# High and low parts placed by 32 direct transfers a sample, and exponentials of sample 1 on ScalarE

**Trace summary.** One profiled execution on the slowest core, in us unless ns is written; L12 is line 12 of the kernel. 1 busy time (PEld: TensorE's weight loads), 2 busy tenths in 40 slices (PEclk: granted clock), 3 DMA queues, 4 the chain that ended last, 5 costly groups with the idle time before them and its releaser, 6 DMA issues.

```text
span 650.0 us, 15018 instructions
## 1 busy us (share of the span) xinstructions
PE 635.3 (98%) x5774; PEld 404.6 (62%) x5774; DVE 534.0 (82%) x1071; ACT 554.6 (85%) x565; POOL 400.2 (62%) x389
## 2 busy tenths in 40 slices
PE   6989998999999999999999999999999999999998
PEld 4656565566666666666666666666666666655665
DVE  2789886888889898898988889898898989978444
ACT  2578886898898889889889898888988888999994
POOL 2246674566757566675766766666675666566673
PEclk9999998999999999999999999999999999999999
DMA  8687696969779594976949598694968759394940
GB/s 231 187 210 186 169 212 163 222 186 220 184 168 219 141 223 135 225 199 145 236 136 223 145 212 212 137 223 137 227 172 186 161 140 211 91 227 106 226 84 33
DMA packets 40465, 116.22 MB, mean 179 GB/s; under 512 B 6090, under 2 KB 27210, under 8 KB 36170
## 3 DMA queue, kind: packets, MB, share of 16 engines
q1 hardware_dynamic: 40010, 115.00, 74.4%
q10 hardware_dynamic: 384, 0.26, 0.2%
HBM read 100.30 MB, written 14.42 MB: 176 GB/s over the span
## 4 chain that ended last, share of the span: by engine, by line
PE 85%; DMA 4%; ACT 4%; DVE 3%; SPq 3%; issue 1%; ACTq 1%; DVEq 0%
PE psum L973 34%; PE psum L982 33%; PE psum L901 5%; PE psum L933 5%; ACT hid L562 2%; PE psum L870 2%; PE psum L915 2%; PE psum L879 2%; DMA wb<-route_scratch 2%; DVE wout L763 1%; PE psum L892 1%; SPq L317 1%; SPq L314 1%; DMA route_scratch<-routeT 1%; DMA hid<-in_w 1%
## 5 line engine op out<-in xcount | busy, mean ns | idle before, releaser
L562 ACT ACTIVATE hid<-psum,b_s 128x1024 f32<-128x1024 f32 x512 | 530.9, 1120 | 64.3 <-PE psum L973 64.3
L475 POOL TENSOR_TENSOR total<-total,wout 128x512 f32<-128x512 f32 x190 | 247.6, 1303 | 146.1 <-DVE wout L763 132.4
L973 PE MATMUL psum<-parts,w_s 128*128 128x512 f32 x1024 | 287.2, 418 | 5.9 <-DVE wout L763 2.2
L763 DVE SCALAR_TENSOR_TENSOR wout<-psum,b_s,wb 128x256 f32<-128x256 f32 x512 | 220.7, 478 | 73.4 <-PE psum L982 69.2
L982 PE MATMUL psum<-hid,w_s 128*32 128x256 f32 x4096 | 248.9, 384 | 0.3 <-ACT hid L562 0.3
L973 PEld LDWEIGHTS psum<-parts,w_s 128*128 128x128 f32 x1024 | 182.8, 188 | 62.8 <-ACT hid L562 19.1
L982 PEld LDWEIGHTS psum<-hid,w_s 128*32 128x32 f32 x4096 | 120.8, 110 | 114.2 <-ACT hid L562 45.5
L470 POOL TENSOR_TENSOR total<-wout 128x512 f32<-128x512 f32 x32 | 41.2, 1287 | 45.3 <-DVE wout L763 45.3
L457 POOL TENSOR_TENSOR lo<-hT,hi 128x256 fp32r<-128x256 f32 x32 | 23.1, 743 | 32.3 <-ACT hi L536 22.7
L901 PE MATMUL psum<-ynT,wm_s 128*128 128x256 f32 x128 | 36.7, 412 | 0.5 <-ACT ynT L525 0.5
L933 PE MATMUL psum<-wo_s,mixT 128*128 128x256 f32 x120 | 33.9, 405 | 0.0
(11 more groups left out here) (64 smaller groups left out, 412.0 us busy)
## 6 DMA issues: line engine op xcount, KB each, us to landing
wb<-route_scratch SPq DMA_DIRECT2D x116, 512.0 KB, 8.8
parts<-parts_scratch SPq DMA_DIRECT2D x62, 256.0 KB, 6.3
xT<-in_xt SPq DMA_DIRECT2D x16, 256.0 KB, 12.7
pf<-in_prof SPq DMA_DIRECT2D x16, 256.0 KB, 11.4
xin<-in_x SPq DMA_DIRECT2D x16, 256.0 KB, 12.8
parts_scratch<-hi SPq DMA_DIRECT2D x31, 128.0 KB
parts_scratch<-lo SPq DMA_DIRECT2D x31, 128.0 KB
out_rows<-fin SPq DMA_DIRECT2D x15, 256.0 KB, 5.2
```

The costliest lines, as they stand in the source:

```text
L475: nc.gpsimd.tensor_tensor(total[:], total[:], wout[:, g, h * HALF:(h + 1) * HALF], ALU.add).then_inc(summed, 1)
L562: nc.scalar.activation(hid[k % 2][:, j], hidden_banks(n), ACT.Gelu, bias=b1_s[:, e:e + 1]).then_inc(gelu_done, 1)
L763: last = nc.vector.scalar_tensor_tensor(out=wout[:, g, at:at + TOK], in0=expert_bank(k, h)[:, j * TOK:(j + 1) * TOK], scalar=b2_s[:, e:e + 1],
L973: last = nc.tensor.matmul(hidden_banks(n)[:, cols], w1_s[:, e], parts[c][:, cols], start=True, stop=True)
```

**Timings so far.**

| what | value |
|---|---|
| time, median of 3 runs | 655.54 us (654.77 to 655.67) |
| the profiled execution's own time | 651.83 us |
| its span | 650.0 us |
| TensorE (PE) busy over the span | 635.3 us, 98% |
| PE busy in 300 to 600 us | 299.76 of 300 us |
| PE busy in 100 to 105 us, granted clock | 3.28 of 5 us, 0.74 |
| VectorE (DVE) / ScalarE (ACT) / GpSimd (POOL) busy | 82% / 85% / 62% |
| DMA queue q1 | 115.00 MB, 74.4% of 16 engines' span |
| chain that ended last | PE 85%, DMA 4%, ACT 4%, DVE 3%, SPq 3% |

**Task.**

```python
# x: (16, 256, 256); every sample has one of 8 profiles
z = relu(x @ Wd[id] + bd[id])                    # 256 -> 128
y = x + z @ Wu[id] + bu[id]                      # 128 -> 256
y = layernorm(y) * g[id] + b[id]
h = y @ Wm + bm
t = h.reshape(16 * 256 * 8, 32)                  # 8 heads of 32
w = softmax(t @ expert_emb)                      # 16 experts
topw, topi = top_k(w, 2)
hmid = gelu(einsum('td,edi->tei', t, W1) + b1)   # all 16 experts, 32 -> 128
eo = einsum('tei,eio->teo', hmid, W2) + b2       # 128 -> 32
comb = (eo[chosen two] * topw).sum()             # per token and head
x + comb.reshape(16, 256, 256) @ Wo + bo
```

**Modification.** The scratch array for the parts is gone. For each half of a sample 16 transfers of 32 KB (high and low, two copies, four heads) go from `hi` and `lo` straight to their places in `parts[c]`, so 32 a sample. The writers of `hi` and `lo` wait for `parts_placed` in place of the stores. Sample 5 is loaded earlier. The exponentials of sample 1 are taken by ScalarE with its table of exponentials, as those of sample 0 were, so VectorE leaves out five of the 19 steps for sample 1, and its remaining steps are dealt out anew; the scaling of sample 2's turned rows (`scale_ynT(2)`) moves from VectorE to ScalarE, and sample 1's routing weights are turned one block earlier.

```diff
@@ constants @@
-FIRST_STEPS = {1: (0, 4), 2: (4, 8), 3: (8, 12), 4: (12, 16)}
+FIRST_STEPS = {1: (0, 3), 2: (3, 7), 3: (7, 12), 4: (12, 19)}
@@ def turned_in(k) @@
-    if k == 6:
-        return 1
     s = k // BLOCKS + 1
-    return s if k % BLOCKS == 5 and s > 1 and real(s) else None
+    return s if k % BLOCKS == 5 and real(s) else None
@@ SyncE @@
-            def store_parts(s):
...
-            def store_first_parts():
...
-            def load_parts(s, c):
...
+            def place_parts(s, c):
+                if s == 0:
+                    sp.wait_ge(first_hi_ready, c + 1)
+                else:
+                    sp.wait_ge(hi_ready, s)
+                    sp.wait_ge(hidden_done, EXPERTS * (CC * (s - 1) + c + 1))
+                place(sp, c, 0, 0, hi[s % 2][:, c])
+                place(sp, c, 0, 1, hi[s % 2][:, c])
+                sp.wait_ge(lo_ready, 2 * s + c + 1)
+                place(sp, c, 1, 0, lo[s % 2][:, c])
+                place(sp, c, 1, 1, lo[s % 2][:, c])
...
-            store_first_parts()
             store_route(0)
             load_first_wb()
-            load_parts(0, 1)
+            place_parts(0, 1)
             load_xT(4)
             load_x(4)
             load_wb_split(0, 1)
-            store_parts(1)
             load_profile(4)
-            load_parts(1, 0)
+            load_sample(5)
+            place_parts(1, 0)
             store_route(1)
             load_wb_split(1, 0)
-            store_parts(2)
             for p in range(1, SAMPLES):
                 if p >= 2:
                     store_out(p - 2)
-                load_parts(p, 1)
+                place_parts(p, 1)
                 load_wb(p, 1)
-                if real(p + 4):
+                if p > 1 and real(p + 4):
                     load_sample(p + 4)
-                if real(p + 2):
-                    store_parts(p + 2)
                 if real(p + 1):
-                    load_parts(p + 1, 0)
+                    place_parts(p + 1, 0)
                     store_route(p + 1)
                     load_wb(p + 1, 0)
@@ GpSimd, low_parts, and ScalarE, high_parts @@
-                    if s == 2 and c == 0:
-                        pool.wait_ge(parts_placed[0], PLACES)
-                    else:
-                        at_least(pool, parts_stored[s % 2][c], 32 * (s // 2 - (s % 2 == 0 and c == 0)))
+                    at_least(pool, parts_placed[c], PLACES * (s - 1))
@@ ScalarE @@
-            def exponentials_0():
-                wait_ldiff(act, 0)
-                nc.scalar.activation(prob[:], ldiff[0][:], ACT.Exp).then_inc(tanh_ready, 1)
+            def exponentials(s):
+                nc.scalar.preload_act_table_set("exp_and_others")
+                wait_ldiff(act, s)
+                if s == 1:
+                    act.wait_ge(choose_step, steps_done(0, CHOOSE - 1))
+                nc.scalar.activation(prob[:], ldiff[s][:], ACT.Exp).then_inc(tanh_ready, 1)
+                nc.scalar.preload_act_table_set("gelu_and_others")
...
                         if j == 3 and k == 2:
                             high_parts(1)
-                        if j == 1 and k == 3:
-                            half_angle(1)
+                            scale_ynT(2)
+                        if j == 3 and k == 3:
+                            exponentials(1)
@@ VectorE @@
-                    if s > 0 or n not in EXP_SKIPS:
+                    if s > 1 or n not in EXP_SKIPS:
                         choose_two(s, n)
...
-                    if name == "turn":
+                    if name == "turn" and s > 2:
                         scale_ynT(s)
...
-                    if k == 5:
-                        choose(1, FIRST_STEPS[4][1], CHOOSE)
-                    if k == 6:
-                        keep_route(1)
-                    if g == 5 and p > 0 and real(p + 1):
+                    if g == 5 and real(p + 1):
                         keep_route(p + 1)
@@ TensorE, hidden @@
-                    if n == 0:
-                        pe.wait_ge(parts_placed[0], PLACES)
-                    else:
-                        pe.wait_ge(parts_loaded[c], 32 * (s + c))
+                    pe.wait_ge(parts_placed[c], PLACES * (s + 1))
```

More of the change, by code:

```diff
@@ L75, in steps_done @@
 def steps_done(s, step):
[L77 to L80, removed]
+    taken = CHOOSE - len(EXP_SKIPS)
+    if s < 2:
+        return taken * s + step + 1 - len([n for n in EXP_SKIPS if n <= step])
+    return 2 * taken + CHOOSE * (s - 2) + step + 1
 def small_stages(k):
@@ L160, in sem @@
             return ctx.enter_context(nc.semaphore(name))
-        parts_d = nc.dram_tensor("parts_scratch", (SAMPLES, CC, 2, HD, HPT, TOK), F32, kind="Internal").ap()
         route_d = nc.dram_tensor("route_scratch", (SAMPLES, HE, TOK), F32, kind="Internal").ap()
@@ L230, in build @@
         head_consts, w1_loaded, tail_consts = sem("head_consts"), sem("w1_loaded"), sem("tail_consts")
-        parts_stored = [[sem(f"parts_stored{i}{c}") for c in range(CC)] for i in range(2)]
         route_stored, out_stored = sem("route_stored"), sem("out_stored")
-        parts_loaded = [sem(f"parts_loaded{i}") for i in range(CC)]
-        parts_placed = [sem("parts_placed0")]
+        parts_placed = [sem(f"parts_placed{i}") for i in range(CC)]
         wb_loaded = [sem(f"wb_loaded{i}") for i in range(CC)]
@@ L531, in high_parts @@
                 for c in range(CC):
-                    if s == 2 and c == 0:
-                        act.wait_ge(parts_placed[0], PLACES)
-                    else:
-                        at_least(act, parts_stored[s % 2][c], 32 * (s // 2 - (s % 2 == 0 and c == 0)))
+                    at_least(act, parts_placed[c], PLACES * (s - 1))
                 nc.scalar.activation(hi[s % 2][:].rearrange("p c t -> p (c t)"), hT[s % 2][:].rearrange("p c t -> p (c t)"),
@@ L571, in _ @@
             place(act, 0, 1, 1, lo[0][:, 0])
-            nc.scalar.preload_act_table_set("exp_and_others")
-            exponentials_0()
-            nc.scalar.preload_act_table_set("gelu_and_others")
+            exponentials(0)
             for p in range(SAMPLES):
@@ L714, in choose_two @@
                 if n == 15:
-                    if s == 0:
-                        dve.wait_ge(tanh_ready, 1)
+                    if s < 2:
+                        dve.wait_ge(tanh_ready, s + 1)
                     else:
```

**Predicted.** TensorE, busy 300 of 300 us in the steady part, was taken as the bound, so only the first 125 us could gain. -3.5 + 1.8 gave about -1.7; 655.5 - 1.9 gave 653.6 us, range 649.5 to 657.5.

**Outcome.** Faster: a run takes 0.54% less time than it did.

The changed kernel took 651.46 us, the median of 13 runs (649.89 to 653.99), against 655.27 us for the kernel before in 13 runs of the same sessions (652.36 to 656.87). The ratio is 0.9946, with a 95% interval of 0.993 to 0.9963: faster by 0.54%. The profiled execution took 650.40 us, and its span is 648.5 us.

The account below looks back on a forecast made before the run.

Parts of the forecast that it names:

- the stores of sample 3: SyncE's queue at 87 us: two scratch stores held it 6.47 us, two more as long, making routing weights late.
- a pass at a lowered clock: TensorE's pass after the matmul at 101.72 us: 3.25 us instead of 1.93, costing about 1.3 us more.
- the larger wait: TensorE before the matmul at 101.72 us: 1.80 us lost to late routing weights.
- the small wait near 122 us: TensorE at 122 us: 0.4 us that goes with the late routing weights.
- The term: Late routing weights of the first samples: about 3.5 us expected back without the scratch stores.
- the 16 transfers of sample 0's second half: SyncE from 39.87 us: issuing ends near 50, landing near 51.7; the matmuls reading them had started at 49.93 us.
- the 2 us won from the scaling on ScalarE: TensorE at 43 to 45 us: the 1.95 us wait for ynT shrinks, but late transfers lose the gain again.
- The net loss there: Sample 0's second half: some 1.8 us lost on top of the 2 us won from ynT.
- new waits: No place given: some half microsecond left over in either direction.
- its case for a slower kernel: Transfers for samples 0 and 1 queue behind 2 MB of routing weights, 3 us late, clock falls: 658.0 us; slower 0.24.
- 16 transfers a half-sample: Steady part: 10 us of issuing per half-sample fits in the 20 us it lasts.

Follow-up runs that it names:

- the placing alone: Changed kernel with sample 1's exponentials, sample 2's scaling and VectorE's step order as before; direct transfers and sample 5's early load kept: 650.98 us, ratio 0.9941.
- The exponentials alone: Kernel before plus sample 1's exponentials and sample 2's scaling on ScalarE, VectorE's steps dealt out anew; scratch stores and loads as before: 654.11 us, ratio 0.998.

**Why the prediction was right in direction and too small.**

The main cause of the 3.8 us: the stores of the high and low parts to the scratch array are no longer in SyncE's in-order queue, so the routing weights of the first samples come in time. It was shown from both sides. With the stores of all samples but the first left in and issued by GpSimd, the old kernel took 651.14 us, as fast as the changed one (651.46 us); with the placing alone, and all of ScalarE's and VectorE's part undone, it took 650.98 us. Between the turns of samples 3 and 6 TensorE needed 115.4 to 115.5 us in all four kernels that had those stores out of that queue, and 119.8 to 122.2 us in the three kernels that kept scratch, stores and loads on it.

Point by point, with the step first:

- That the stores of sample 3, which held SyncE's queue from 87 to 100 us, made the routing weights late and cost TensorE waits near 101 and 122 us and a pass at a lowered clock: the stores were the cause, but for the larger wait not these. VectorE waited until 100.01 us for weights that had been issued at 81.45 us, ahead of the stores of sample 3. With those stores moved behind, VectorE still waited 2.78 us at this place and TensorE 1.52 us, and the kernel took 654.61 us, no faster. Ahead of these weights stood the stores of sample 2 (72.51 to 77.08 us) and two loads of parts; with the stores on GpSimd the weights were issued at 77.25 us, and VectorE did not wait. Only the small wait near 122 us fits the step: the store of its weights, right behind those of sample 3, took 6.40 us, and with sample 3's stores moved that wait was gone. The term was also too small: it was put at 3.5 us, and the traces give 4.46 us between the turns of samples 3 and 5 (81.40 us before, 76.94 after).
- That the 16 transfers of sample 0's second half would end issuing near 50 us and be needed earlier, so that the 2 us won from the scaling on ScalarE are lost again: held. They ended at 49.88 us, the matmuls began at 51.17 us, and the wait for ynT shrank from 1.95 to 0.17 us for nothing. The net loss there was put at 1.8 us and came to 1.2 us. The exponentials alone made the old kernel about 1 us faster (654.11 us, ratio 0.998), and on top of the placing they added nothing (651.46 with, 650.98 us without).
- That new waits would come to half a microsecond in either direction: failed. Sample 1's first half came 1.92 us late, behind the load of sample 5, which had been put just ahead of its transfers. With that load back in its old place the changed kernel took 649.20 us, 2.3 us less. The prediction had this wait only in its case for a slower kernel.
- That 16 transfers a half-sample fit in the steady part: held, TensorE is busy 299.73 of 300 us from 300 to 600 us. Stores ahead of the placings do not fit there: with stores that nothing reads put back into the same queue the changed kernel took 706.05 us, where the queue also waited 36.6 us in all for `hi` of a later sample.

The sum: the terms, -3.5 and +1.8, give -1.7 us; -1.9 was then taken off, with no term for the other 0.2. The timed difference was -3.8 us, twice that. The two traced executions differ by only 1.5 us, close to the sum, but by luck: the first term was 1 us too small, while the missed hole before sample 1 and 1.1 us behind the turn of sample 6 (0.65 us of it in one longer pass at 386 us, cause open) were put at nothing.

The other 2.3 us of the timed difference were not traced. The traced execution of the old kernel, at 651.83 us, lay below all 13 timed runs (652.36 to 656.87), and what the runs show is that the old kernel's executions differ in their granted clock. Of 23 further timed runs of it 12 had a mean granted clock of 0.990 (654.77 to 656.70 us) and four 0.995 or more (652.56 to 654.02 us); the traced one had 0.995. All 13 runs of the changed kernel had 0.992 or 0.995. A second traced execution, of 658.03 us, was of the old kernel with sample 3's stores moved, whose code is the same up to 87 us: from the turn of sample 0 to that of sample 3 it took 63.21 us and not 60.54, with a granted clock of 0.86 and not 0.93 from 10 to 35 us and of 0.93 and not 1.00 from 35 to 60 us. So part of the spread lies in the opening, ahead of the late weights. How much of the 2.3 us is longer waits and how much lowered clock stays open.

What of the stores' hold costs most stays open too: they occupy the sequencer while they are issued, and the store of the routing weights behind them also lands later (6.40 us, against 1.97 us until its loads start after the change). In the changed kernel the weights of sample 1's second half are even issued later than before, at 87.01 us, and come in time because they land sooner: no load of routing weights needed more than 12.2 us there, against 17.0 us in the old kernel. No run took the hold and the landing apart, and none moved the stores of sample 2 alone.

The Trainium skill, on the page "DMA: Bandwidth & Descriptors", section "Bandwidth", advises transfers of at least 1 MiB and calls those under 64 KB descriptor-dominated; the figures beside that rule are of loads from HBM. Here, with transfers inside SBUF, 16 of 32 KB do not lose against two loads of 256 KB: with the placing alone the kernel took 650.98 us, with the stores on GpSimd's queue and the 256 KB loads kept 651.14 us. What cost the old kernel time in its first samples was how late the awaited routing weights came, not the size of a transfer. The same page, section "SWDGE vs HWDGE vs iDMA", states that DMAs issued from GpSimd and those issued from SyncE feed different queues inside each DMA engine. The trace agrees, in that the profile counts the moved stores on a queue of their own (7.96 MB), where none was held more than 0.885 us.

**What to carry to other kernels.**

In a queue that issues in order, ask first what stands behind each transfer: a store whose data is needed only much later can be the dearest one, if a load on the critical path is behind it. Moving such stores to another engine's queue won as much here (651.14 us) as removing them did (651.46 us). Find the one that does the harm by the issue time of the load that is awaited: moving back one sample's stores won nothing (654.61 us), since the weights of the larger wait had been issued ahead of them and another wait came one sample later. And a single trace can be of an execution that most timed runs do not match: look at where its own time and granted clock lie among them before sizing the gain.

**What was not expected of the hardware.**

- A 128 KB store that mostly holds SyncE's sequencer for 0.53 to 0.57 us held it for up to 5.79 us in the kernel before, whereas the 504 transfers of 32 KB that SyncE issues after the change held it for at most 1.73 us each.
- An ACT_TABLE_LOAD between two activations took 1.28 us; two of them and an exponential over 128x256 came to 3.0 us from the end of the gelu before to the next instruction. The Trainium skill, page "ScalarE: Activation LUTs", section "What ACT_TABLE_LOAD costs", states about 1283 ns for the load, which agrees, and about 1380 ns of drain on top of each, which this trace does not show: the two loads and the exponential already fill the 3.0 us.
